# Eight unrolled rounds of attention heads and experts, or seven of them as a hardware loop

## The chip, the cores and the metric

The program runs on one core of one Trainium2 chip. The metric is device time in microseconds (us) for one execution, as the median of several runs. Engines are named as in the profile: PE is TensorE (PEld is its weight load), DVE is VectorE, ACT is ScalarE, POOL is GpSimd and SP is SyncE, which here only issues DMAs. Each engine has its own instruction stream, and the streams meet only at semaphores.

## The reference

Two transformer layers over 1024 tokens of width 256, batch 1, all in float32. Each layer normalises its input once and adds attention and a feed-forward part to the same residual. Layer 1 is the one that matters here:

```python
xn = _layernorm(x)
x = x + _L1_attn_ref(xn, ...) + _L1_ffn_ref(xn, ...)
# attention: 16 heads, causal
scores = g * (qs @ ksem.T) / 8 + (1 - g) * (rope(qg) @ rope(kg).T) / 8
out = softmax(where(causal, scores, -1e9)) @ v        # v: 128 wide
attn = concat(out) @ wo
# feed-forward: shared expert of 512, and the top 4 of 32 experts of width 96
y = sum_e comb[:, e] * ((silu(x @ gate_e.T) * (x @ up_e.T)) @ down_e.T)
```

## The kernel before

`build` runs four stages one behind the other: `project_layer0`, `attend_layer0`, `join_layer0` (they end near 309 us) and `layer1`. Float32 products are made of three products of fp32r parts: each operand is split into a high part (ACT copies it) and a low part (DVE or POOL subtracts), and PE multiplies high by high, low by high and high by low. So behind each product of PE stand a copy and a subtraction on other engines.

`layer1` has a prologue (router, shared expert, first head's queries, keys and values; to about 382 us) and then `NEG` = 8 **rounds**. One round does `HPI` = 2 heads of attention and `EG` = 4 experts, whose 384 hidden rows are 3 tiles of 128; each head's half of the round (`hh` 0 or 1) carries three "pair" units of the experts. The order of the work in a half is written out by hand for each engine, in `PE_ORDER`, `ACT_ORDER`, `DVE_ORDER` and `POOL_ORDER`: strings of steps such as `T0 S2 pair0 S3`. The steps are:

- `S`n: scores of one 128-row tile of queries (PE, lines 1581 and 1584), the row maximum (DVE, L1308), the exponential with its row sum (ACT, L1160), then the reciprocal of the sum (DVE, L1313, step `inv`) and the division (POOL, L1471). Steps `S8` and `S9` already belong to the next head.
- `T`n: transposes of a tile of probabilities (PE, L1639, which waits for POOL's division through semaphore `normed`), high part (ACT, L1217), low part (DVE, L1421).
- `pv`: probabilities times values (PE, L1662), head high part (ACT, L1232) and low part (DVE, L1441).
- `pair`: gate and up projection of an expert tile (PE, L1535), tanh (ACT, L1141), three DVE products (L1256, L1260, L1263).
- `qk`: queries and keys of the next head (PE, L1535) and their rotation (DVE, L1281 or L1283, then L1296). Its first step also copies the next head's gate, `gs_now` (DVE, L1433).
- `v`: values of the next two heads (PE, L1557; DVE, L1301). `out`: output projection (PE, L1571) added to `acc` (DVE, L1270).
- `ow`, `qkw`, `vw`, `gu_mid`, `gu_end`: splitting of weights that SP loads ahead (ACT, L1136; POOL, L1453).

Semaphores only count up: each wait is for a number that grows with the round. The class `Head` works out those numbers (`self.unit`, `self.slot`, `self.tu` and others are all `it` times a constant plus a constant), and `body(h, it)`, one such function for each engine, emits one half with them. `rounds(engine, body)` (line 1056) calls `body` for every half. Before the change `it` is a Python number, so each wait compares with a constant and each DMA of SP has a constant address.

An instruction holds one wait. Where a step waits for two or three semaphores, the further waits stand ahead of it as semaphore instructions that the engine's sequencer carries out itself; the listings of the order show them in the bracket of the instruction that they stand ahead of, and the profile calls them DVEq, PEq and so on when they are on its chain.

Of the kernel before, what the change touches and what calls it, by code (L numbers as in the profile page):

```python
# [53 lines left out]
NEG = NE // EG  # L54
# [792 lines left out]
def layer1(nc, d, ctx, sb, bank, ident, ident_bf, mask_bf, xT_hi, xT_lo, acc, comb_scratch, early):  # L847
# [207 lines left out]

    def rounds(engine, body):

        for it in range(NEG - 1):
            for hh in range(HPI):
                body(Head(it, hh, False), it)  # L1060
        for hh in range(HPI):
            body(Head(NEG - 1, hh, True), NEG - 1)

    with nc.Block() as block:
        @block.sync
        def _(sp):
# [25 lines left out]
            def body(h, it):  # L1092
# [21 lines left out]
                if not h.last_round:  # L1114
                    for n, split in enumerate((GU_MID[h.hh], GU_END[h.hh])):
                        if split is not None:
# [4 lines left out]
                                         .rearrange("o p n -> (o p) n")).then_inc(gu_in, 16)  # L1121

            rounds(sp, body)
            sp.wait_ge(unit_free, Head(NEG - 1, HPI - 1, True).unit + LAST_UNITS)
            for k in range(KT):
# [4 lines left out]
        def _(act):  # L1130
# [75 lines left out]
            def body(h, it):  # L1206
                for name, n in steps(ACT_ORDER, h.hh, h.last_round):
# [33 lines left out]
                    elif not h.last_round:  # L1241
                        at = ("gu_mid", "gu_end").index(name)
                        split = (GU_MID, GU_END)[at][h.hh]
                        if split is not None:
                            part_hi(gu_hi[split[0]][:], gu_raw[:], gu_in, (h.gu + at) * 16 + 16, h.unit + split[1],
                                    gu_hi_done)

            rounds(act, body)

        @block.vector  # L1250
        def _(dve):
# [156 lines left out]
            def body(h, it):  # L1408
                if h.hh == 0:
                    dve.wait_ge(cb_in, it * 16 + 32)  # L1410
                for name, n in steps(DVE_ORDER, h.hh, h.last_round):
# [31 lines left out]
                    elif name == "out":  # L1443
                        out_add(h.first_unit("out", n), n, h.places["out", n])

            rounds(dve, body)

        @block.gpsimd
# [318 lines left out]
```

## Time and profile before

| what | us |
|---|---|
| median of 3 runs | 1106.34 |
| lowest and highest of the 3 | 1099.42 and 1106.36 |
| the profiled execution, its own time | 1106.36 |
| its span, first to last instruction | 1104.6 |
| rounds 0 to 7, start of the first to end of the last | 381.7 to about 1104 |

The profile is of one execution. Its span is 1.76 us shorter than its own time, and its own time is within 0.02 us of the median. A busy share is a share of the span; matmuls are pipelined and their ends are modelled, so PE's busy time says whether it is kept supplied and not how near it is to its peak. "Chain" is the chain of work that ended last, followed back from the last instruction. "Granted clock" (PEclk) is TensorE's clock as a share of 2.4 GHz: 1.00 is 2.4 GHz and 0.50 is 1.2 GHz.

### The profile page before, as it was taken

To read this page: it belongs to the slowest core of one execution; us is meant where nothing else is said; L and a number is where in the kernel's file an instruction comes from. 1 tells how busy PE (TensorE), PEld (TensorE's weight loads), DVE (VectorE), ACT (ScalarE), POOL (GpSimd) and SP (SyncE) were. 2 spreads that over 40 slices of the span, in tenths; PEclk is the share of its full clock that TensorE was granted. 3 is DMA by queue.
4 is the path that set the end of the run, shared out by engine and by line. 5 is a ranking of instruction groups with operands and counts; after the bars stand their busy time and mean duration, and the time that the engine had idled before them with its cause. 6 is when DMAs were issued, how large, how long until landed. Compare 5 with 4: busy or idle time off the path is not lost.

```text
span 1104.6 us, 15520 instructions
## 1 busy us (share of the span) xinstructions
PE 988.5 (89%) x5701; PEld 753.1 (68%) x5701; DVE 792.2 (72%) x1338; ACT 477.2 (43%) x981; POOL 401.8 (36%) x352
## 2 busy tenths in 40 slices
PE   4797999977777879999999999999999999999996
PEld 3684544533644758787787787777878778777775
DVE  5687555630558568868968868877896896987883
ACT  3322554553232344444544535545444453453552
POOL 2430000010034344635525535454463452544441
PEclk9895588786889989999999999999999999999999
DMA  5630121100030210200200020020020020001000
GB/s 223 229 88 1 31 60 31 32 1 1 21 110 16 60 46 10 68 25 1 56 22 25 11 67 25 10 67 25 11 67 25 1 52 25 25 10 49 15 1 38
DMA packets 19452, 46.41 MB, mean 42 GB/s; under 512 B 3033, under 2 KB 4705, under 8 KB 19105
## 3 DMA queue, kind: packets, MB, share of 16 engines
q1 hardware_dynamic: 19376, 45.43, 13.6%
q8 instruction: 45, 0.74, 0.3%
q14 instruction: 31, 0.25, 0.1%
HBM read 37.81 MB, written 7.61 MB: 41 GB/s over the span
## 4 chain that ended last, share of the span: by engine, by line
PE 50%; DVE 16%; issue 3%; DMA 1%; ACT 1%; POOL 0%; SPq 0%; DVEq 0%; ACTq 0%
PE bank L1535 15%; PE bank L1571 10%; PE bank L1662 8%; PE bank L1581 8%; PE bank L1639 4%; PE bank L1557 4%; DVE d_pT_lo L1421 3%; DVE d_swap L1281 2%; DVE d_swap L1283 2%; DVE d_g_act L1260 1%; DVE d_neg_max L1308 1%; DVE d_rot L1281 1%; DVE d_rot L1296 1%; DVE d_g_act L1256 1%; DMA d_vw_raw<-in_w_v 1%
## 5 line engine op out<-in xcount | busy, mean ns | idle before, releaser
L1471 POOL TENSOR_SCALAR d_probs<-d_probs,d_row_inv 128x1024 f32<-128x1024 f32 (+7 forms) x128 | 101.4, 794 | 227.0 <-DVE d_row_inv L1313 226.5
L1160 ACT ACTIVATE d_probs<-bank,d_neg_max 128x1024 f32<-128x1024 f32 (+7 forms) x128 | 95.5, 746 | 96.5 <-DVE d_neg_max L1308 93.9
L598 DVE TENSOR_REDUCE b_maxes<-bank 128x2 f32<-128x1024 f32 (+2 forms) x96 | 89.5, 956 | 37.3 <-PE bank L626 20.4
L1421 DVE TENSOR_TENSOR d_pT_lo<-bank,d_pT_hi 128x512 fp32r<-128x512 f32 x192 | 98.5, 547 | 21.1 <-ACT d_pT_hi L1217 13.6
L1217 ACT CAST d_pT_hi<-bank 128x512 fp32r<-128x512 f32 x192 | 84.9, 483 | 65.7 <-PE bank L1639 65.0
L1535 PE MATMUL bank<-xT_hi,d_gu_hi 128*128 128x512 f32 x224 | 97.0, 433 | 9.8 <-DVE d_g_act L1256 5.6
L1308 DVE TENSOR_REDUCE d_neg_max<-bank 128x1 f32<-128x1024 f32 (+7 forms) x128 | 95.1, 748 | 11.3 <-PE bank L1584 11.1
L1639 PE MATMUL bank<-ident,d_probs 128*128 128x128 f32 x576 | 83.0, 277 | 17.7 <-DVE d_pT_lo L1421 15.9
L575 ACT ACTIVATE b_probsT<-bank 128x512 f32<-128x512 f32 x140 | 76.0, 593 | 48.6 <-PE bank L626 40.2
L1535 PE MATMUL bank<-xT_hi,d_gu_lo 128*128 128x512 f32 x224 | 90.5, 404 | 0.0
L1535 PE MATMUL bank<-xT_lo,d_gu_hi 128*128 128x512 f32 x224 | 90.4, 403 | 0.0
L1639 PEld LDWEIGHTS bank<-ident,d_probs 128*128 128x128 f32 x576 | 65.7, 142 | 35.9 <-issue 15.1
L1458 POOL TENSOR_TENSOR d_hid_lo<-d_hid,d_hid_hi 128x512 fp32r<-128x512 f32 x56 | 78.0, 1394 | 28.6 <-ACT d_hid_hi L1146 27.7
L1581 PE MATMUL bank<-d_k_hi,d_q_hi 128*128 128x512 f32 x192 | 73.0, 380 | 5.4 <-ACT d_probs L1160 5.4
L1270 DVE TENSOR_TENSOR acc<-acc,bank 128x512 f32<-128x512 f32 x72 | 49.5, 687 | 39.3 <-PE bank L1571 39.2
L1662 PE MATMUL bank<-d_pT_hi,d_v_hi 128*128 128x512 f32 x192 | 69.8, 364 | 8.1 <-DVE d_rot L1283 6.4
L1662 PE MATMUL bank<-d_pT_hi,d_v_lo 128*128 128x512 f32 x192 | 68.5, 357 | 0.0
L1662 PE MATMUL bank<-d_pT_lo,d_v_hi 128*128 128x512 f32 x192 | 68.1, 355 | 0.0
L1581 PE MATMUL bank<-d_k_hi,d_q_lo 128*128 128x512 f32 x192 | 66.7, 347 | 0.0
L1581 PE MATMUL bank<-d_k_lo,d_q_hi 128*128 128x512 f32 x192 | 66.5, 346 | 0.0
L1535 PEld LDWEIGHTS bank<-xT_hi,d_gu_hi 128*128 128x128 f32 x224 | 43.8, 196 | 25.5 <-DVE d_rot L1281 5.5
L1535 PE MATMUL bank<-xT_hi,d_qkw_hi 128*128 128x512 f32 x128 | 55.4, 433 | 5.8 <-DVE d_g_act L1256 2.4
(238 smaller groups left out, 2544.9 us busy)
## 6 DMA issues: line engine op xcount, KB each, us to landing
gu_raw<-in_gu SPq DMA_DIRECT2D x24, 256.0 KB, 2.6
d_cb<-comb_scratch SPq DMA_DIRECT2D x9, 512.0 KB
qk_raw<-in_w_qk SPq DMA_DIRECT2D x16, 256.0 KB, 6.3
d_ow_raw<-in_ow_b SPq DMA_DIRECT2D x8, 384.0 KB, 3.2
q_stack<-a_part_hi SPq DMA_DIRECT2D x4, 512.0 KB, 5.4
k_stack<-a_part_hi SPq DMA_DIRECT2D x4, 512.0 KB, 5.1
d_vw_raw<-in_w_v SPq DMA_DIRECT2D x8, 256.0 KB, 10.3
d_ow_raw<-in_ow_a SPq DMA_DIRECT2D x8, 256.0 KB, 10.2
```

The costliest lines, as they stand in the source:

```text
L598: nc.vector.tensor_reduce(maxes[:, p % 2, c, :, i], bank[:, first:first + 2, 0:w], AX_X, ALU.max, negate=True).then_inc(maxed, 1)
L1160: nc.scalar.activation(probs[s % NP_][:, 0:width(s)], score_bank(s, width(s)), ACT.Exp, bias=neg_max[:, h.col(s)], accum_out=row_sum[:, h. ...
L1217: nc.scalar.copy(pT_hi[c][:, j:j + blocks, col:col + P], bank[:, T_BANK + tu % 2, 0:blocks * P].rearrange("p (b q) -> p b q", b=blocks)).t ...
L1308: nc.vector.tensor_reduce(neg_max[:, h.col(s)], score_bank(s, width(s)), AX_X, ALU.max, negate=True).then_inc(maxed, 1)
L1421: nc.vector.tensor_tensor(pT_lo[c][:, j:j + blocks, col:col + P], bank[:, T_BANK + tu % 2, 0:blocks * P].rearrange("p (b q) -> p b q", b=b ...
L1458: nc.gpsimd.tensor_tensor(hid_lo[:, buf_n, cols], hid[par][:], hid_hi[:, buf_n, cols].bitcast(F32), ALU.subtract).then_inc(hid_lo_done, 1)
L1471: nc.gpsimd.tensor_scalar(probs[s % NP_][:, 0:width(s)], probs[s % NP_][:, 0:width(s)], row_inv[:, h.col(s)], 1.0, ALU.mult, ALU.mult).the ...
L1535: last = nc.tensor.matmul(unit_bank(place), parts(a, k), b[:, k, cols], start=(k == 0 and n == 0), stop=(k == KT - 1 and n == 2))
L1571: last = nc.tensor.matmul(unit_bank(place), w, m, start=(q == 0), stop=(q == len(todo) - 1))
L1581: last = nc.tensor.matmul(out, a["q"][:, rows], b["k"][:, cols], start=(n == 0), stop=(n == 2 and not diagonal))
L1639: last = nc.tensor.transpose(bank[:, T_BANK + tu % 2, b * P:(b + 1) * P], probs[n % NP_][:, (j + b) * P:(j + b + 1) * P], ident[:])
L1662: last = nc.tensor.matmul(unit_bank(place)[:, q:CH], a[:, j, h.hh, :], b[c][:, j, q:CH], start=(j == 0 and m == 0), stop=(j == len(pieces) ...
```

## The change

```diff
     def rounds(engine, body):
 
-        for it in range(NEG - 1):
+        with engine.Fori(0, NEG - 1) as it:
             for hh in range(HPI):
                 body(Head(it, hh, False), it)
         for hh in range(HPI):
             body(Head(NEG - 1, hh, True), NEG - 1)
```

`Fori` makes a loop that the engine's sequencer runs: the body is in the program once, `it` is a register, and a compare-and-branch at the end goes back to the top six times. Rounds 0 to 6 are in the loop on all five engines; round 7 stays unrolled behind it. All numbers that `Head` works out from `it` become register arithmetic: a multiplication and an addition (one row named ISA, two register operations fused) or one addition (REGISTER_ALU). Every wait in the loop compares with a register, SP's weight loads have register addresses, and so has the copy at L1433.

What one round holds besides its work, by the listing of the order: PE 81 REGISTER_ALU and 7 ISA rows, DVE 93 and 19, ACT 72 and 12, POOL 33 and 5, SP 6 and 12; none of them was there before. A part of the register instructions takes over a wait that stood in a semaphore instruction of its own before. Counted in the built program, the sequencer-only instructions of one round go from 30 to 93 on PE, from 45 to 138 on DVE, from 32 to 98 on ACT, from 16 to 55 on POOL and from 8 to 27 on SP. Those among them that hold a wait are 30 and then 32 on PE, 45 and then 49 on DVE, and on ACT and POOL 32 and 16 as before.

**DVE, the start of the first half of a round** (`T0 S2 pair0 S3`), before:

```order
L1421 TENSOR_TENSOR d_pT_lo<-bank,d_pT_hi 128x4x128 [waits d_pT_hi_done,d_cb_in]
L1421 TENSOR_TENSOR d_pT_lo<-bank,d_pT_hi 128x4x128 [waits d_pT_hi_done]
L1308 TENSOR_REDUCE d_neg_max<-bank 128x1 [waits d_scored]
L1256 SCALAR_TENSOR_TENSOR d_g_act<-d_hid,bank 128x512 [waits d_hid_done,d_tanh_done]
L1260 TENSOR_TENSOR d_g_act<-d_g_act,bank 128x512 [waits d_unit_free,d_unit_done]
```

and after, where the first two rows are the way into the loop and its top:

```order
L1058 UNCONDITIONAL_BRANCH
L1058 ISA
L1420 ISA [waits d_cb_in]
L1421 TENSOR_TENSOR d_pT_lo<-bank,d_pT_hi 128x4x128 [waits d_pT_hi_done]
L1420 REGISTER_ALU
L1421 TENSOR_TENSOR d_pT_lo<-bank,d_pT_hi 128x4x128 [waits d_pT_hi_done]
L1307 REGISTER_ALU
L1308 TENSOR_REDUCE d_neg_max<-bank 128x1 [waits d_scored]
L1254 ISA
L1255 REGISTER_ALU [waits d_tanh_done]
L1256 SCALAR_TENSOR_TENSOR d_g_act<-d_hid,bank 128x512 [waits d_hid_done]
```

The order of the work is the same. A register instruction stands ahead of nearly every operation, and the wait for `tanh_done`, which stood in a semaphore instruction, is now held by a register instruction.

**DVE, the copy of the next head's gate and the first rotation** (step `qk0`), before:

```order
L1433 COPY d_gs_now<-d_gs 128x1 [waits d_gate_step,d_rotated]
L1281 SCALAR_TENSOR_TENSOR d_swap<-bank,d_gs_now,d_sin 32x512 [waits d_rotated,d_unit_done,d_gate_step]
L1281 SCALAR_TENSOR_TENSOR d_swap<-bank,d_gs_now,d_sin 32x512
L1281 SCALAR_TENSOR_TENSOR d_rot<-bank,d_gs_now,d_cos 128x512 [waits d_qk_lo_done]
L1296 TENSOR_TENSOR d_rot<-d_rot,d_swap 64x512 [waits d_unit_free,d_rope_step]
```

and after:

```order
L1431 ISA
L1432 ISA [waits d_rotated]
L1433 ISA [waits d_gate_step]
L1433 COPY d_gs_now<-d_gs 128x1
L1434 REGISTER_ALU
L1286 REGISTER_ALU [waits d_gate_step]
L1281 SCALAR_TENSOR_TENSOR d_swap<-bank,d_gs_now,d_sin 32x512 [waits d_rotated,d_unit_done]
L1281 SCALAR_TENSOR_TENSOR d_swap<-bank,d_gs_now,d_sin 32x512
L1292 REGISTER_ALU
L1281 SCALAR_TENSOR_TENSOR d_rot<-bank,d_gs_now,d_cos 128x512 [waits d_qk_lo_done]
L1294 ISA
L1296 TENSOR_TENSOR d_rot<-d_rot,d_swap 64x512 [waits d_unit_free,d_rope_step]
```

Seven more rows stand here, most of them between or ahead of short operations.

**PE, where a round ends and the next begins** (the last products of `out3`, then the transposes `T0`), before:

```order
L1571 MATMUL bank<-d_hid_lo,d_ow_hi 128x512
L1571 MATMUL bank<-d_hid_hi,d_ow_hi 128x512
L1571 MATMUL bank<-d_hid_hi,d_ow_lo 128x512
L1571 MATMUL bank<-d_hid_lo,d_ow_hi 128x512
L1639 MATMUL bank<-ident,d_probs 128x128 [waits d_normed]
```

and after:

```order
L1571 MATMUL bank<-d_hid_hi,d_ow_hi 128x512
L1571 MATMUL bank<-d_hid_hi,d_ow_lo 128x512
L1571 MATMUL bank<-d_hid_lo,d_ow_hi 128x512
L1058 REGISTER_ALU
L1058 COMPARE_AND_BRANCH
L1639 MATMUL bank<-ident,d_probs 128x128 [waits d_normed]
```

The register is counted up and the branch goes back to the ISA row of line 1058, which is followed by the same `T0` (L1639); the last row shown is that of round 7.

## Rows read from the trace of the kernel before

**Rows 1.** The profile page: span, then busy time of each engine.

```profile
span 1104.6 us, 15520 instructions
...
PE 988.5 (89%) x5701; PEld 753.1 (68%) x5701; DVE 792.2 (72%) x1338; ACT 477.2 (43%) x981; POOL 401.8 (36%) x352
```

**Rows 2.** The page, part 4: the chain that ended last, by engine.

```profile
PE 50%; DVE 16%; issue 3%; DMA 1%; ACT 1%; POOL 0%; SPq 0%; DVEq 0%; ACTq 0%
```

**Rows 3.** Busy time by stretch, one round each, with instruction counts.

```profile
core 0: us, PE busy (x) PEld busy (x) DVE busy (x) ACT busy (x) POOL busy (x), PEclk, DMA share, GB/s
482.50:572.10 89.60, 86.27 (x461) 69.98 (x460) 73.12 (x124) 42.40 (x92) 43.08 (x38) 1.00 0.11 32
572.10:662.90 90.80, 87.74 (x461) 71.07 (x460) 73.08 (x124) 42.29 (x92) 43.06 (x38) 0.98 0.11 31
...
933.10:1022.90 89.80, 86.48 (x461) 70.02 (x460) 73.39 (x124) 42.38 (x92) 42.55 (x38) 1.00 0.09 26
```

**Rows 4.** Chain in time order, one VectorE stretch: start us, us, what.

```profile
894.45 0.04 DVEq L1288
...
895.07 0.07 DVE d_gs_now L1433
...
895.92 0.03 issue
...
897.50 0.03 issue
897.53 0.02 DVEq L1295
897.55 0.04 issue
...
906.06 0.04 issue
```

**Rows 5.** Timeline of TensorE where one round meets the next: start us, us.

```profile
571.90 0.40 PE L1571 MATMUL bank<-d_hid_lo,d_ow_hi 128*128 128x512 f32 x1
572.14 1.03 PE L1639 MATMUL bank<-ident,d_probs 128*128 128x128 f32 x8
...
578.04 0.93 PE L1639 MATMUL bank<-ident,d_probs 128*128 128x128 f32 x7
...
579.55 0.48 PE L1535 MATMUL bank<-xT_hi,d_gu_hi 128*128 128x512 f32 x1
```

**Rows 6.** Timeline of VectorE at the same place.

```profile
572.34 0.69 DVE L1270 TENSOR_TENSOR acc<-acc,bank 128x512 f32<-128x512 f32 x1 [0.32 <-PE bank L1571]
573.46 1.29 DVE L1421 TENSOR_TENSOR d_pT_lo<-bank,d_pT_hi 128x512 fp32r<-128x512 f32 x2 [0.44 <-ACT d_pT_hi L1217]
...
576.42 0.69 DVE L1256 SCALAR_TENSOR_TENSOR d_g_act<-d_hid,bank 128x512 f32<-128x512 f32 x1 [0.80 <-ACT d_hid L1141]
```

**Rows 7.** The chain again, TensorE late in a round.

```profile
915.82 1.93 PE bank L1662 x12
917.75 2.15 PE bank L1571 x9
919.90 2.87 PE bank L1557 x24
```

**Rows 8.** The page, part 3: the two queues that fetch instructions.

```profile
q8 instruction: 45, 0.74, 0.3%
q14 instruction: 31, 0.25, 0.1%
```

**Rows 9.** DMA issues: KB, us from issue to landing.

```profile
c_wr<-in_router SPq DMA_DIRECT2D x1, 34.0 KB, 1.7
```

**Rows 10.** What TensorE sat idle for before line 1639, whole run: us, times.

```profile
  POOL d_probs L1471: 15.3, 26
```

**Rows 11.** TensorE in the same piece of two rounds.

```profile
545.90:549.30 3.40, 3.03 (x13) 1.00 0.76 186
636.50:639.90 3.40, 3.40 (x10) 0.51 0.89 218
```

## The prediction, made before the changed kernel was run

> **What bounds the kernel now.** I read the page first: the span is 1104.6 us, PE is busy for 89% of it, DVE for 72%, ACT 43%, POOL 36% [rows 1]. The chain that ended last says whether that means anything: half of it is PE's work, 16% DVE's and 3% "issue", and nearly nothing is DMA, ACT or POOL [rows 2]. Then I took the part that the change touches, by windows of one round each. A round takes 89.60 us and PE is busy for 86.27 of them, so PE idles 3.3 us a round; DVE is busy for 73.1, ACT 42.4, POOL 43.1 [rows 3]. So PE is what a round is made of. It is held up only where it waits for a run of DVE's work: in the second half of a round the chain lies on DVE from 894.45 to 906.06, 11.6 us [rows 4]. The reader should see that anything put on ACT, POOL or SP has room, that anything put on PE counts unless PE's sequencer is ahead of its array, and that DVE counts for about a sixth of the time.
>
> The change leaves all work and its order as they are. What it adds is sequencer work, in the seven rounds that are looped: per round 63 more sequencer-only instructions on PE, 93 on DVE, 66 on ACT, 39 on POOL, 19 on SP, and a compare-and-branch on each at the end, of which six go back. What it removes is nothing that stood on the chain: the waits are the same, and nearly all are still held where they were.
>
> **Price of one sequencer instruction.** The trace of before has no register instruction. The nearest thing in it is a semaphore instruction on DVE. Between two operations with none between them stands a gap of 0.03 us (at 895.92); where one stands between them it is 0.03 + 0.02 + 0.04 = 0.09 us (897.50 to 897.59) [rows 4]. So 0.06 us where it is exposed, and nothing where the engine is still busy with the operation ahead of it. I use 0.06 for every engine; that it is the same for register arithmetic is an assumption.
>
> **DVE.** Upper bound: all 93 cost 0.06 wherever the chain is on DVE, 16% of the time [rows 2]: 93 x 0.16 x 0.06 = 0.9 us a round, 6.3 us in seven rounds. Lower bound: 0, since a DVE operation takes 0.7 us for 512 columns [rows 6], which covers ten such instructions, and only one to three stand between two of them. Exposed are those behind a short operation: `gs_now`, which holds the chain for 0.07 us [rows 4], has register rows on both sides. I take four a round (two in each half), 0.24 us, so 1.7 us in seven rounds.
>
> **PE.** What matters is whether PE's sequencer is ahead of the array. Where `out0` (three waits) follows `pv1` and `v0` (two waits) follows `out0`, the pieces join without a gap: 915.82 + 1.93 = 917.75, and 917.75 + 2.15 = 919.90 [rows 7]. So the semaphore instructions between them were done while earlier products ran, and register instructions there would be hidden too. They show where the sequencer itself stands at a late wait. For line 1639 PE's idle time ends 26 times with POOL's division, in eight rounds [rows 10], so three times a round; there a register instruction now holds the wait. Three times 0.06 is 0.2 us a round and 1.3 us in seven. Lower bound 0. Upper bound, if PE's sequencer is never ahead: 63 x 0.5 (PE's share of the chain) x 0.06 = 1.9 us a round, 13.2 in all. I take 1.3, since rows 7 speak for the low end.
>
> **ACT, POOL, SP.** ACT and POOL idle for more than half of each round [rows 3] and have 0 to 1% of the chain [rows 2]; cover for 66 x 0.06 = 4.0 us on ACT and 2.3 us on POOL. SP only issues loads for buffers that are used later in the round, and DMA has 1% of the chain. All at 0; without that cover it is part of the second rival's bound.
>
> **The way back.** Six times each engine's next instruction lies behind it. The two instruction queues moved 45 and 31 packets, and 0.74 MB in 45 is 16 KB each [rows 8]: the program is fetched in blocks as it runs. The trace has no backward branch. Its cost is between 0 and one load from memory; the nearest row is the 34 KB load of the router, 1.7 us from issue to landing [rows 9]. On PE I take 0: ahead of the branch stand the nine products of `out3`, 0.24 us apart (571.90 to 572.14 [rows 5]), and nothing among them or between them and the branch holds a wait on the sequencer, so PE has more than 2 us of work in hand. On DVE the sequencer reaches the branch when it has passed on the last `out` addition (starts 572.34); 1.7 us later is 574.1, while the first operation of the next round starts at 573.46: 0.6 us late [rows 6]. DVE has 0.80 us of idle time before 576.42 to take that up, and PE needs that half's first low parts only for `T1` at 578.04, and the release by L1256 only at 579.55 [rows 5, 6]. ACT's last wait of a round is for a maximum made well before `out3` ends, and POOL's next work comes later. So 0; upper bound 6 x 1.7 = 10.2 us.
>
> The Trainium skill speaks against this change here: its page Runtime: NRT & Kernel Launch, section Instruction fetch mechanics, has it that a taken branch to a block outside the window forces a DMA fetch before execution goes on, and that kernels had better unroll. The block size above agrees with that page; whether the stall is covered is what decides, and if it is not, the first rival's time is the result. The page Advanced Engine Details and Errata, section Control Flow Timing, prices a compare-and-branch at about 108 ns; by it seven would be 0.8 us if exposed. No row of before shows one.
>
> **The clock.** Of the six rounds between 482.5 and 1022.9 two have a granted clock of 0.98; the one shown takes 90.80 us [rows 3]. In it the piece of `pv` at 636.50 has 0.51 (1.2 GHz) after a stretch in which PE waited for DVE; the same piece of the round before has 1.00 (2.4 GHz) [rows 11]. One such dip costs 90.80 - 89.60 = 1.2 us. Small shifts can bring a dip into every round or take all away: -2.4 to +4.8 us. I take 0.
>
> **Sum.** The profiled execution took 1106.36 us, the median is 1106.34, so I add to 1106.4: 1.7 + 1.3 + 0 + 0 + 0 = 3.0 us, which gives 1109.4 us. That is 0.3% and no change that can be told: about 1% (11 us) is what a measurement of this kernel tells from none.
>
> **Rivals.**
> First, **the refetch is exposed** (slower). Place: the six ways back, on PE. It decides from the point where fetching and refilling take longer than what PE has in hand, some 2 us of `out3`. For it: blocks come from memory, and a load of comparable size takes 1.7 us, close to that limit. Against it: [rows 7], PE's sequencer is ahead there. Time: 1109.4 + 10.2 = 1119.6 us. Chance 0.18.
>
> Second, **the sequencers are not ahead** (slower), because a wait on a register is handled otherwise than one on a constant, so that register instructions show wherever the chain passes: 6.3 + 13.2 = 19.5 us, 1125.9 us. For it: nothing in the trace of before has such a wait. Against it: a register instruction behind an operation that has started is still covered by it. Chance 0.13.
>
> Third, **nothing is exposed and the clock dips go**: 1106.4 - 2.4 = 1104.0 us. For it: the dips hang on small shifts. Against it: DVE's stretches become longer if anything, and such a stretch is what precedes a dip. Chance 0.06. More than 1% faster would need 11 us out of the 7 x 3.3 = 23 us that PE idles in these rounds, and no wait is taken away; 0.03 holds that and a shorter program's unknown gains, if the instruction fetch cost something in before that the views don't show.
>
> The forecast itself has 0.60. Faster by over 1%: 0.03. Within 1%: 0.60 + 0.06 = 0.66. Slower by over 1%: 0.18 + 0.13 = 0.31. **Range:** the low end is the third rival's 1104 less 3 us, since single runs of before spread down to 1099.42. The high end must take in both slower rivals at their price, 1126, and part of both together: 1130.
>
> **What would show it.** In the changed kernel's windows, a looped round should take 89.6 to 90.5 us with 460 products, PE idle under 4.2 us. DVE's operations in a stretch like [rows 4] should be 0.03 us apart except around `gs_now`. At the seams, PE's `T0` should start 0.24 us behind the last product of `out3`, with no idle time; DVE's first low part should start up to 0.6 us later than now. Round 7 should be unchanged. I am wrong if PE stands idle for over 1 us at the six seams (first rival), if idle time of PE grows throughout a round, by over 1.6 us (second), or if the dips at 0.5 in PEclk come in every round, which would add 4.8 us without any wait to blame.

## The result, and the profile after

| | before | after |
|---|---|---|
| median, us | 1106.32 (4 runs, 1099.42 to 1106.36) | 1135.22 (4 runs, 1133.46 to 1139.42) |
| span of the profiled execution, us | 1104.6 | 1129.1 |

The looped kernel takes 1.0262 times as long, with a 95% interval of 1.0211 to 1.0312: slower by 2.6%. The ratio is over seven executions of it: the three that are not in the table took 1125.99, 1131.19 and 1133.94 us. The profiled one, with its span of 1129.1 us, is some 4 us below the median. Some executions of any of these kernels, the one before among them, take some 20 us longer, and where one was profiled the extra time lay in layer 0, which is the same in all of them; where an experiment below has no ratio it had too many of those, and its rounds are read instead.

The head of the page after and its chain by engine, to set beside [rows 1, 2]:

```profile
span 1129.1 us, 17549 instructions
...
PE 997.7 (88%) x5701; PEld 756.0 (67%) x5701; DVE 796.5 (71%) x1338; ACT 477.7 (42%) x981; POOL 399.6 (35%) x352
...
PE 40%; DVE 18%; issue 11%; DVEq 1%; DMA 1%; ACT 1%; POOL 0%; SPq 0%; ACTq 0%
```

The work is the same, instruction for instruction, and 2,029 sequencer instructions have come on top. What changed is the chain: PE has lost ten points of it, and "issue" has gone from 3% to 11%. "Issue" is time in which an engine waited for nothing that the profile shows, so the next question is which engine, and where. The windows come first, three of the rounds 1 to 6 ([rows 3] shows three of before):

```profile
core 0: us, PE busy (x) PEld busy (x) DVE busy (x) ACT busy (x) POOL busy (x), PEclk, DMA share, GB/s
479.50:574.40 94.90, 88.74 (x462) 70.98 (x460) 74.36 (x124) 42.50 (x92) 42.28 (x39) 0.98 0.11 29
574.40:669.60 95.20, 88.96 (x463) 71.16 (x462) 74.20 (x124) 42.51 (x92) 42.36 (x39) 0.98 0.11 29
...
764.50:857.30 92.80, 87.29 (x461) 69.85 (x460) 73.38 (x124) 42.35 (x92) 42.63 (x39) 1.00 0.10 30
```

Five of the six rounds take about 95 us with a granted clock of 0.98; one takes 92.80 at 1.00. So the loss has two layers: 3.2 us in every round at full clock, and some 2 us more where the clock dips. Together the six rounds take 568.3 us, against 540.4 before: 27.9 us more. (The spans differ by 24.5, since the stretch ahead of round 1 was 3.2 us shorter in this execution, and what follows round 6 0.2 us.)

In the next round, from 669.5 to 764.4, the waits of DVE name the engine. Engine, line, what it waited for, us in total, times, longest:

```profile
DVE d_pT_lo L1421 <- issue: 4.5, 2, 3.0
```

4.5 us in two pieces, ahead of the first two low parts of the round, and nothing like it before, where that operation waited 0.44 us for ACT [rows 6]. The chain in order of time shows what stands there (start us, us, what):

```profile
670.10 0.06 DVE acc L1270
670.16 0.03 issue
670.19 0.06 DVEq L1058
670.25 3.34 issue
673.60 0.06 DVEq L1058
673.66 0.05 issue
673.71 0.05 DVEq L1420
673.75 0.05 issue
673.80 0.69 DVE d_pT_lo L1421
674.49 1.43 issue
675.93 0.04 DVEq L1420
```

Read from the top: the last addition of the round starts at 670.10; 670.19 is the compare-and-branch of line 1058; and then DVE's sequencer does nothing for 3.34 us before the first instruction of the loop, the fused register operation of line 1058 at 673.60. Three instructions in (the last is the low part at 673.80) it stops again, for 1.43 us behind that low part's end. PE meets both. Its `T0` starts right behind the last product of `out3`, as before, so its own way back costs nothing; then:

```profile
669.46 1.04 PE L1639 MATMUL bank<-ident,d_probs 128*128 128x128 f32 x8
...
675.36 0.61 PE L1639 MATMUL bank<-ident,d_probs 128*128 128x128 f32 x4
676.76 0.55 PE L1639 MATMUL bank<-ident,d_probs 128*128 128x128 f32 x3 [0.79 <-DVE d_pT_lo L1421]
678.64 0.50 PE L1581 MATMUL bank<-d_k_hi,d_q_hi 128*128 128x512 f32 x1 [1.34 <-ACT d_probs L1160]
```

`T1` starts 5.90 us behind `T0` in both kernels (578.04 - 572.14 in [rows 5]). But its last three products now wait 0.79 us for a low part, since the bank that they write is still read, and `S4` waits 1.34 us more for an exponential whose row maximum stood behind the second low part in DVE's queue. The first product of the experts, 7.41 us behind `T0` before [rows 5], comes 10.2 us behind it (679.66).

What fetched the code shows in the page's part 3, which stood at 45 and 31 packets [rows 8]:

```profile
q8 instruction: 23, 0.38, 0.1%
q14 instruction: 45, 0.37, 0.1%
```

The two queues went opposite ways. The 16 KB queue lost half its packets; the 8 KB queue has more of them than before, although the program is shorter. In one round, 669.6 to 764.5, the transfers of the second queue are these, and none of the first:

```profile
q14 instruction: 5, 0.04, 0.1%
```

So one way back fetches five blocks of 8 KB. Counted in the built program, DVE's loop is 262 instructions long, and an instruction takes 64 bytes, so a block holds 128. Where the loop lies against the blocks I take from the second stall: it comes behind the third instruction of the loop, so the top is three instructions ahead of the end of its block (place 125, counted from 0), and the loop touches four blocks.

The clock, finally, in three pieces of 3.4 us that begin 9.9 to 10.1 us behind the `T0` of rounds 3, 4 and 5 (windows, columns as above):

```profile
679.40:682.80 3.40, 3.40 (x10) 2.59 (x10) 2.82 (x7) 1.57 (x5) 2.46 (x3) 0.51 0.00 0
774.40:777.80 3.40, 3.13 (x15) 2.25 (x15) 3.37 (x9) 1.88 (x5) 2.48 (x3) 1.00 0.00 0
867.10:870.50 3.40, 3.40 (x10) 2.54 (x9) 2.90 (x7) 1.54 (x5) 2.46 (x3) 0.51 0.00 0
```

A granted clock of 0.51 (1.2 GHz) right behind the two holes of PE, where 10 products get done instead of 15; the middle one stayed at 1.00 (2.4 GHz).

### The profile page after: what moved, and what is told of

It reads as the page before. It is cut to its first block, busy times and chain, and to the rows that moved or that the text cites. A ratio compares the mean times of both kernels' runs of the same rounds, so it can differ in the third digit from the quotient of the medians.

```text
span 1129.1 us, 17549 instructions
## 1 busy us (share of the span) xinstructions
PE 997.7 (88%) x5701; PEld 756.0 (67%) x5701; DVE 796.5 (71%) x1338; ACT 477.7 (42%) x981; POOL 399.6 (35%) x352
## 4 chain that ended last, share of the span: by engine, by line
PE 40%; DVE 18%; issue 11%; DVEq 1%; DMA 1%; ACT 1%; POOL 0%; SPq 0%; ACTq 0%
PE bank L1535 11%; PE bank L1571 10%; PE bank L1662 7%; PE bank L1581 6%; PE bank L1557 4%; DVE d_pT_lo L1421 3%; DVE d_g_act L1260 2%; DVE d_neg_max L1308 2%; PE bank L1639 2%; DVE d_swap L1283 2%; DVE d_g_act L1256 2%; DVE d_swap L1281 1%; DVE d_rot L1281 1%; DVE d_rot L1283 1%; DMA d_vw_raw<-in_w_v 1%
## 5 line engine op out<-in xcount | busy, mean ns | idle before, releaser
L1535 PE MATMUL bank<-xT_hi,d_gu_hi 128*128 128x512 f32 x224 | 100.0, 447 | 11.7 <-DVE d_g_act L1256 5.7
L1639 PE MATMUL bank<-ident,d_probs 128*128 128x128 f32 x576 | 85.1, 279 | 21.5 <-DVE d_pT_lo L1421 18.9
L1639 PEld LDWEIGHTS bank<-ident,d_probs 128*128 128x128 f32 x576 | 65.6, 142 | 42.4 <-DVE d_pT_lo L1421 28.2
L1535 PE MATMUL bank<-xT_hi,d_gu_lo 128*128 128x512 f32 x224 | 92.4, 413 | 0.0
L1263 DVE TENSOR_TENSOR d_hid<-d_g_act,d_cb 128x512 f32<-128x512 f32 x56 | 62.3, 1113 | 2.6
```

The lines of the kernel that those rows point to most:

```text
L1535: last = nc.tensor.matmul(unit_bank(place), parts(a, k), b[:, k, cols], start=(k == 0 and n == 0), stop=(k == KT - 1 and n == 2))
L1639: last = nc.tensor.transpose(bank[:, T_BANK + tu % 2, b * P:(b + 1) * P], probs[n % NP_][:, (j + b) * P:(j + b + 1) * P], ident[:])
```

## The experiments

My theory after this reading: all of the loss is DVE's, and it is the fetch of its code behind the branch, which hangs on where the loop lies against the blocks. Rivals: the loops of the other engines take part; register instructions and register waits cost all along the round; or the branch itself costs what it costs, wherever the loop lies. Line numbers in these kernels are one to five higher than in the one before. A "clean" round is one without a clock dip.

**Only DVE unrolled, and only DVE looped.** Two kernels, with the test `is not` in the first and `is` in the second:

```diff
-        with engine.Fori(0, NEG - 1) as it:
-            for hh in range(HPI):
-                body(Head(it, hh, False), it)
+        if engine is not nc.vector:
+            with engine.Fori(0, NEG - 1) as it:
...
+        else:
+            for it in range(NEG - 1):
...
```

> Only DVE is unrolled again, as before the change; PE, ACT, POOL and SP keep the loop. Theory (DVE's refetch): nearly all of the 29 us is DVE standing still at the way back, 3.4 us behind the branch and 1.4 us more behind the loop's first L1421, so the time falls to 1106 to 1111 us and a round to 89.6 to 90.4 us. Rival (register instructions and register waits on all engines): PE's 63, ACT's 66 and POOL's 39 added instructions a round stay, so the time stays above 1118 us.

> The mirror image: DVE alone has the loop, the other four engines are unrolled. Theory (DVE's refetch): as slow as the change, 1130 to 1137 us, with the same 3.4 us behind DVE's branch. Rival (all engines share the cost): 1110 to 1120 us.

Unrolled on DVE alone, the rounds take 89.6 to 89.7 us, a clean round of before. Its four executions took 1104.17 to 1125.76 us, median 1123.64. Looped on DVE alone, the rounds take 93.0 to 95.5 us, the median is 1139.65 us, and the ratio 1.0294 (1.0218 to 1.0370): the whole loss, with every other engine unrolled. The first kernel was run again for its ratio:

> The kernel of the first experiment once more (DVE unrolled, PE, ACT, POOL and SP looped), because its other executions were too far apart for a ratio. If all of the loss is DVE's, the rounds 1 to 6 take 89.6 to 89.7 us with no clock dip, the kernel 1102 to 1107 us and the ratio is 0.995 to 1.002. If the other four engines' loops cost something of their own, the rounds are over 90 us and the ratio over 1.003.

1105.02 us over 12 runs, ratio 0.9993 (0.9978 to 1.0008). One of its rounds, all of which take 89.6 to 89.7 us:

```profile
572.27:661.90 89.63, 86.62 (x462) 70.02 (x460) 73.18 (x124) 42.48 (x92) 42.53 (x38) 1.00 0.11 31
```

So the loops of PE, ACT, POOL and SP cost nothing that can be measured, with their branches and all of their register instructions.

This kernel also gives the block size by a second way. The other engines fetch nothing in these rounds, and DVE runs straight through 1014 instructions from 482.58 to 1020.55, rounds 1 to 6. Of the 16 KB queue there is no packet in them, and of the other:

```profile
q14 instruction: 8, 0.07, 0.0%
```

1014 in 8 blocks of 8 KB is 127 each, as 128 to a block would have it.

**The same loop, moved inside its blocks.** A count of semaphore increments that nobody waits for stands ahead of the loop on DVE. Nothing else changes; the body stays 262 instructions long. Kernels with 3, 64, 125 and 126 of them were run.

```diff
+            for _ in range(3):
+                dve.sem_inc(padding)
             rounds(dve, body)
```

> The change with three semaphore increments, which nobody waits for, ahead of DVE's loop. Theory: DVE fetches its program in 8 KB blocks of 128 instructions, and the loop's top stands three instructions before a block's end, so DVE stalls twice, for the top's block and then for the next one. With the top moved to a block's start the second stall (1.4 us of idle time behind the first L1421, about 2 us of delay) is gone: 1135 - 7 x 1.6 = 1124 us; and as the 262 instructions of the body then touch three blocks and not four, the first stall could go too: 1108 us. Rival (what follows a backward branch is slow wherever it stands): 1135 us, unchanged.

> The same with 64 increments, so that the loop's top stands in the middle of a block (about 61 instructions behind its start), with 67 instructions to run before the next block is needed. Theory: the second stall is gone here too, since the next block is fetched while those run, and again three blocks hold the body: as with three increments, 1108 to 1124 us. Rival (unchanged whatever the place): 1135 us. If only the exact start of a block helps, this one stays slow and the other does not.

By the place given above, with 3 the top is the first instruction of a block and the body lies in three. It takes 1107.53 us over 10 runs, ratio 1.0006 (0.9980 to 1.0033). Three increments take back the 28 us, with every branch, register instruction and register wait in place. Its round, and DVE's first low parts behind the seam:

```profile
664.04:754.14 90.10, 86.79 (x461) 70.12 (x460) 73.52 (x124) 42.43 (x92) 42.64 (x38) 1.00 0.12 31
```

```profile
665.29 1.29 DVE L1422 TENSOR_TENSOR d_pT_lo<-bank,d_pT_hi 128x512 fp32r<-128x512 f32 x2 [0.28 <-ACT d_pT_hi L1218]
```

The low part waits for ACT again and starts 1.25 us behind `T0` (before: 573.46 - 572.14 = 1.32 [rows 5, 6]). In that round neither queue fetches a block, and in the whole run the 8 KB queue moved 16 packets instead of 45:

```profile
q14 instruction: 16, 0.12, 0.0%
```

With 64 the top is in the middle of a block and the body again in three; the rounds take 90.0 to 90.1 us. Its whole time has no ratio: the four executions took 1104.89 to 1125.25 us, median 1115.19.

**The edge of the third block, to the instruction.** By the same count, 125 increments let the body end exactly where its third block ends, and 126 put only its last instruction, the branch, into a fourth.

> 125 increments ahead of DVE's loop. Theory (DVE keeps three blocks of 128 instructions and no fourth): the top moves from place 125 of its block to place 122, the 262 instructions end exactly with the third block, and nothing is fetched again: rounds of 90.1 us, 1103 to 1109 us. Rival (the loop is fast only when its top is near a block's start or middle, as with 3 and 64 increments, since what counts is how long the next block has to arrive): 6 instructions ahead of the boundary are hardly more than 3, so 1125 to 1135 us.

> One increment more than the run before. Theory (three blocks and no fourth): now the compare-and-branch alone lies in a fourth block, so every way back fetches again: 3.4 us behind the branch and a second stall at the boundary five instructions on, rounds of 93 to 95.5 us, 1130 to 1137 us. Rival (distance to the boundary decides): the same as the run with 125, whatever that is.

125 takes 1109.51 us, ratio 1.0060 (1.0028 to 1.0092), rounds of 90.1 us as with 3. (The kernel before had 1102.66 us on this chip and 1107.69 on that of the two above, so the ratio is higher at nearly the same time.) 126 takes 1126.55, ratio 1.0224 (1.0174 to 1.0275); four rounds take 92.4 to 92.7 us and two, which have a clock dip, 94.5 and 94.6. One instruction in 262 costs 17 us. The chain of the second at a seam has both stalls again:

```profile
673.52 0.06 DVEq L1059
673.58 3.46 issue
677.04 0.06 DVEq L1059
...
677.87 0.68 DVE d_pT_lo L1422
678.55 0.85 issue
679.40 0.04 DVEq L1308
```

The second stall now comes after five instructions of the loop instead of three. 126 is two short of a whole block, so a top that was 3 instructions ahead of a block's end is now 5 ahead: the second stall moved as the place foretold, and the edge between 125 and 126 gives the same place once more. In both kernels the first instruction of the next block comes 5.7 to 6.3 us behind the branch (675.93 - 670.25 in the changed kernel, 679.40 - 673.58 here), so the second stall is the next block, which has not arrived. With 125 the top is 6 instructions ahead of a block's end and nothing stalls, since nothing is fetched.

**The first stall without the second.** If that is so, a top far ahead of a boundary has the first stall alone. Here 103 increments put it there, 28 instructions ahead, and 24 further ones in the body make it 286 long, two more than three blocks hold; its pair has 22 (11 in place of 12) and fits.

```diff
                     elif name == "v":
+                        for _ in range(12 if n in (1, 2) and not h.last_round else 0):
+                            dve.sem_inc(padding)
```

> 103 increments ahead of the loop put the top at place 100 of its block; 24 more inside the body, where DVE is idle between the v steps of the second half, make it 286 instructions, two beyond three blocks. Theory: the fetch behind the branch comes back (3.4 us), but the second stall is smaller, since 28 instructions and their operations run before the next block is needed: rounds of 91.5 to 94 us, 1118 to 1130 us. Rival (distance to the boundary decides): no stall, rounds of 90.1 us, 1103 to 1109 us.

> The same with 22 increments inside the body, 284 instructions, which end exactly with the third block. It is the control of the run before: theory: no fetch again, rounds of 90.1 us, 1103 to 1109 us. If the increments inside the body themselves cost something, it shows here, as rounds above 90.1 us without a gap behind the branch.

1116.82 us, ratio 1.0119 (1.0083 to 1.0154), against 1109.08, ratio 1.0057 (1.0034 to 1.0081). A round of each:

```profile
666.02:757.37 91.35, 87.19 (x461) 69.95 (x460) 73.31 (x124) 42.38 (x92) 42.80 (x38) 1.00 0.11 31
```

```profile
663.64:753.73 90.09, 86.77 (x462) 70.08 (x461) 73.51 (x124) 42.48 (x92) 42.71 (x38) 1.00 0.11 31
```

and in the first of them DVE's first low parts and PE's `T1` and `S4`:

```profile
670.44 1.29 DVE L1422 TENSOR_TENSOR d_pT_lo<-bank,d_pT_hi 128x512 fp32r<-128x512 f32 x2 [3.44 <-issue]
...
671.91 0.93 PE L1644 MATMUL bank<-ident,d_probs 128*128 128x128 f32 x7
673.67 0.50 PE L1586 MATMUL bank<-d_k_hi,d_q_hi 128*128 128x512 f32 x1 [0.82 <-ACT d_probs L1161]
```

One stall of 3.44 us, both low parts behind it in one piece, and no clock dip in any round. The first instruction behind the boundary comes some 10 us behind the branch, when the next block, which came 5.7 to 6.3 us behind it above, is there. The first stall alone is worth 1.3 us a round: PE's `T1` comes at its old place (671.91 - 666.02 = 5.89 us behind `T0`), and only `S4` is late, by 0.82 us of idle time. The second adds 1.5 us a round, and only kernels that have it have clock dips behind PE's holes at the seams.

**The last 0.45 us.** The fitting loops have rounds of 90.1 us, not 89.65. PE falls behind at two places, once in each half, where it waits for the first rotation. The chain there, before and after:

```profile
585.62 0.07 DVE d_gs_now L1433
585.69 0.02 issue
585.71 0.76 DVE d_swap L1281
```

```profile
687.90 0.07 DVE d_gs_now L1433
687.98 0.03 issue
688.00 0.04 DVEq L1286
688.04 0.05 issue
688.09 0.02 DVEq L1288
688.11 0.06 issue
688.17 0.10 DVE d_swap L1281
```

From the start of the copy to that of the rotation it is 0.09 us before and 0.27 after: 0.18 more, 0.36 in the two halves of a round, most of the 0.45. The experiment takes the fitting loop with 3 increments and moves the copy, with its waits, from `qk0` to the start of the half:

```diff
+                if not h.last_head:
+                    dve.wait_ge(rotated, h.qk)
+                    dve.wait_ge(gate_step, h.h + 5)
+                    nc.vector.tensor_copy(gs_now[:], gs[:, bass.ds(h.h + 1, 1)]).then_inc(gate_step, 1)
                 for name, n in steps(DVE_ORDER, h.hh, h.last_round):
...
                         if n == 0:
-                            dve.wait_ge(rotated, h.qk)
-                            dve.wait_ge(gate_step, h.h + 5)
-                            nc.vector.tensor_copy(gs_now[:], gs[:, bass.ds(h.h + 1, 1)]).then_inc(gate_step, 1)
                             dve.wait_ge(gate_step, h.h + 6)
```

> This is the loop with three semaphore increments ahead of it on DVE (rounds of 90.1 us, no stall behind the branch), and the copy to gs_now with its waits is moved from the step qk0 to the start of each half. My theory: the 0.45 us a round that are left against the kernel before stand at the two first rotations, where three register instructions, a copy of 0.07 us and two more register instructions lie between PE's product and DVE's first operation on it. With the copy gone from there the rounds take 89.6 to 89.8 us, and the kernel 1103 to 1106 us, a ratio of 0.997 to 1.000 against before. Rival: the 0.45 us come from register instructions all along the half, or from the wait of qk's first rotation itself; then the rounds stay at 90.0 to 90.2 us.

```profile
572.35:661.96 89.61, 86.62 (x462) 70.08 (x461) 73.62 (x124) 42.44 (x92) 42.64 (x38) 1.00 0.11 31
```

1103.57 us over 12 runs, ratio 0.9969 (0.9951 to 0.9988) against before, and 89.6 us in each of the six rounds: against the loop with 3 increments the move gives back 0.49 us a round. Looped on all engines, it has the lowest ratio of the study, 0.3% below before. Where that 0.3% comes from no run settles. The two dips of before cost 2.5 us in its profiled execution and this kernel has none, but the kernel with DVE unrolled has none either, and stands at 0.9993.

## Why the prediction was wrong, point by point

The rounds 1 to 6 of the profiled executions give the terms. A round is taken from `T0` to `T0`: 89.65 us is a clean round of before, 90.10, 91.38 and 92.90 one of the fitting loops, of the loop with the first stall alone, and the one clean round of the changed kernel.

| term, six rounds | how worked out | us |
|---|---|---|
| register instructions | 6 x (90.1 - 89.65) | 2.7 |
| first stall | 6 x (91.38 - 90.10) | 7.7 |
| second stall | 6 x (92.90 - 91.38) | 9.1 |
| clock dips, after less before | what is left: (568.3 - 6 x 92.90) - (540.4 - 6 x 89.65) | 8.4 |
| sum | measured: 568.3 - 540.4 | 27.9 |

- **What bounds the kernel.** Right: PE makes the round, and ACT, POOL and SP had room.
- **Price of one sequencer instruction.** Too low: on DVE register operations take 0.04 to 0.06 us with some 0.05 between them where nothing covers them, so each costs 0.09 to 0.11 us (673.60, 673.71 and 673.80 in the chain above), against 0.06.
- **DVE's register instructions.** Right in place, `gs_now`; I took 0.24 us a round, and it is 0.45, or 2.7 us in six rounds where I had 1.7 in seven.
- **PE's register instructions.** I took 1.3 us; the kernel with PE looped and DVE unrolled shows none (89.6 to 89.7 us a round), so those at the waits of line 1639 show nothing either.
- **The way back.** This is the step that failed. "On PE I take 0" held: in the round shown PE's `T0` follows `out3` at once, and no block of the 16 KB queue is fetched. For DVE I had it "0.6 us late", to be absorbed by 0.80 us of idle time, "So 0; upper bound 6 x 1.7 = 10.2 us". Three things were off. The stall is 3.4 us and not the 1.7 of a load. There is a second one of 1.4 us, because the top of the loop lies three instructions ahead of a block's end and the next block isn't there either; I had not asked how many blocks the loop touches, although its length can be counted in the built program and 8 KB blocks could be read from [rows 8], 0.25 MB in 31 packets. And a late second low part holds not only `T1` but, through a row maximum and an exponential, `S4`. Measured: 7.7 + 9.1 = 16.8 us where I had 0 and a bound of 10.2.
- **The clock.** Taken at 0 with 4.8 us as the high end; 8.4 measured. All five dips among the six rounds begin 8.8 to 10.4 us behind `T0`, at the end of PE's two holes or right behind them, and of the kernels profiled only those with the second stall have dips there (the one with 126 increments in two rounds of six, the one with DVE alone looped in four). So they go with that stall. Each costs 2.0 to 2.6 us above a clean round against 1.1 to 1.3 before, though it is 3.4 us long in both; no run settles why.
- **The rivals.** The first, an exposed refetch, had the right cause but the wrong engine, PE, and with it the wrong limit, 2 us of `out3` in hand, and the wrong price, 10.2 us. The second, sequencers that are not ahead, is refuted by the loop with three increments: 1.0006. The third, the dips go, is what the fitting loops show in rounds 1 to 6; with the 0.45 us a round that the register instructions cost, their time is that of before.
- **The range.** 1101 to 1130 us took the two slower rivals at their price; the refetch costs 16.8 us and not 10.2, and dips came with it. The median, 1135.22, lies above the range.

The Trainium skill, page Runtime: NRT & Kernel Launch, section Instruction fetch mechanics, has it that a taken branch to a target outside the window waits for a DMA fetch, and advises unrolling. The trace agrees where the body is over three blocks: 3.4 us behind the branch. I named that rule and weighed it against what PE had in hand and against DVE's 0.80 us of idle time; DVE's was too little for 3.4 us. I had also written that "the block size above agrees with that page": it was read from the 16 KB queue, and the blocks that decided are DVE's, of 8 KB (0.37 MB in 45 packets). The advice to unroll holds for the kernel as changed, and does not for the same loop three instructions further on. The price of a compare-and-branch that the Trainium skill, page Advanced Engine Details and Errata, section Control Flow Timing, gives (about 108 ns) lies between what the traces show on DVE (0.06 us) and on PE (0.21 us); it decided nothing.

## What to carry to other kernels

Before looping an engine's stream, count its body in instructions and see how many fetch blocks it touches, top and branch included; a few idle instructions ahead of the loop can move it by enough. Ask the question of each engine: the one with the longest body was safe here and the second longest was not. And price a wait on the engine that feeds PE by everything queued behind it, not by its first consumer.

## What the runs showed of the hardware

- On DVE, blocks of 8 KB are 128 instructions, and a loop that touches three is run from what is held: no block fetched in any of the six rounds. One that touches four fetches five in each round, even where the fourth holds only the branch.
- Behind such a branch DVE's sequencer stands for 3.3 to 3.7 us. Where the end of the top's block comes after three or five instructions it stands again, until 5.7 to 6.3 us behind the branch, which leaves DVE idle for 1.4 to 1.8 us with three and 0.8 to 1.1 with five; with 28 instructions to the boundary it doesn't.
- PE's loop is 1013 instructions and is never fetched again: the 16 KB queue moved 23 packets in every kernel with PE looped and 45 with PE unrolled. ACT's (190 instructions), POOL's (93) and SP's (45) are not either; the instruction after the branch starts 0.1 to 0.2 us after the branch does on all four.
- Where it fits, DVE's next instruction starts 0.24 to 0.32 us after the branch does.
